# Further probability buffers, and other places for the low parts, clears and projection splits, in a two-block attention kernel

### Which function is being tuned?

```python
x = x + _layernorm(_L0_attn_ref(_layernorm(x, axis=-1), L0_attn_Wq, L0_attn_Wk, L0_attn_Wv, L0_attn_Wo), axis=-1)
x = x + _layernorm(_L0_ffn_ref(_layernorm(x, axis=-1), L0_ffn_router_prob, ...), axis=-1)

def _L0_attn_ref(x, Wq, Wk, Wv, Wo):          # 8 heads of 64, causal, rotary q and k
    q, k = apply_rope(q), apply_rope(k)
    scores = jnp.einsum('bhqd,bhkd->bhqk', q, k) * scale
    scores = jnp.where(causal[None, None], scores, jnp.asarray(-jnp.inf, dtype=scores.dtype))
    attn = jnp.einsum('bhqk,bhkd->bhqd', jax.nn.softmax(scores, axis=-1), v)
    return attn.transpose(0, 2, 1, 3).reshape(b, t, H * D) @ Wo.T

def _L0_ffn_ref(x, ...):                      # 8 heads of 16, not causal
    for e in range(e_cnt):                    # a quarter of the tokens each
        xe = x[:, e * n:(e + 1) * n, :]
        xn = _layernorm(xe, norm_w, norm_b)
        m = d // 2 ** e                       # uses only the first 128, 64, 32, 16 features
        xm = xn[..., :m]
        qs.append(jnp.einsum('bnm,dm->bnd', xm, q_w[:, :m]) + q_b)   # k and v alike
    ...
    attn = jax.nn.softmax(jnp.einsum('bhqd,bhkd->bhqk', q, k) * scale, axis=-1)
    attn_out = jnp.einsum('bhqk,bhkd->bhqd', attn, v)
    ...                                       # narrow output projections, plus x
```

### What was edited?

Slots for exponentials: a unit takes the slot whose last use lies furthest back among those that are open. Besides the 6 slots of "probs" there are now the 4 of the dead sums, 4 in dead tables (two halves of "rope", two buffers of "rtmp") and 4 in "ot"; each set opens at a unit of its own and once its last reader is done. "joined" gets its own memory. The low parts of four weight splits are computed by GpSimd (new semaphore low_done) and no longer by VectorE. Each clear of 128 x 4096 is issued as 8 clears, one for each head. For the projections of the second block ScalarE writes both the value (for q scaled by a factor, with a bias scaled likewise) and the high part from PSUM, and VectorE only makes the low part; its copy and its scaling, tensor_scalar from rqk to rtmp, are gone. The two masks are zeroed ahead of VectorE's other work. The number of warming matmuls at the start is 9 in place of 14. The scheduler's durations, its priorities and three constants are replaced, so that the order of items on every engine is another.

```diff
-WARM = 14
+WARM = 9
...
+SUM_SLOTS, TURN_SLOTS, OUT_SLOTS = 4, 4, 4
+
+
+def opened(slot):
+
+    if slot < NP:
+        return 0
+    if slot < NP + SUM_SLOTS:
+        return len(UNITS1) + 4 * HT
+    if slot < NP + SUM_SLOTS + TURN_SLOTS:
+        return UNIT_AT["unit1", STEPS - 2, 0, 0]
+    return UNIT_AT["unit2", 0, 1, 0, 0, 0]
+
+
 def slots():
 
-
-
-
-    at, before, holder = [], [], {}
+    at, before, last = [], [], {}
     for u in range(len(UNITS)):
-        v = u - LAST_BLOCK
-        at.append(u % NP if v < 0 else (v + LAST_BLOCK % NP) % (NP + SUM_SLOTS))
-        before.append(holder.get(at[u]))
-        holder[at[u]] = u
+        free = [k for k in range(NP + SUM_SLOTS + TURN_SLOTS + OUT_SLOTS) if u >= opened(k)]
+        slot = min(free, key=lambda k: last.get(k, -1))
+        at.append(slot)
+        before.append(last.get(slot))
+        last[slot] = u
     return at, before
 
 
-SUM_SLOTS = 4
-LAST_BLOCK = len(UNITS) - 4 * HT
 SLOT_OF, BEFORE_IN_SLOT = slots()
 
 
-def sums_before(u):
-
-    if u >= LAST_BLOCK and SLOT_OF[u] >= NP and BEFORE_IN_SLOT[u] is None:
-        return STEPS - 2 + (SLOT_OF[u] - NP) // 2
-    return None
+def opened_by(u):
+
+    slot = SLOT_OF[u] - NP
+    if slot < 0 or BEFORE_IN_SLOT[u] is not None:
+        return None
+    if slot < SUM_SLOTS:
+        return ("sum1", STEPS - 2 + slot // 2), "P"
+    if slot < SUM_SLOTS + TURN_SLOTS:
+        return ROTS[-1], "G"
+    return ("oproj", 1), "P"
...
+    if k == "wsplit" and item[1]:
+        return "AG"
...
 PULL = {
...
 }
-SLACK, RESERVED, STAY = 0.89, 0, 463.3
+SLACK, RESERVED, STAY = 1.35, 0, 424.0
...
-        low2 = rtmp[:, 0].rearrange("p x t -> p (x t)")
...
-        joined = rope[:, 1, 0:2 * HT * 4 * (D2 + 1)].rearrange("p (b t h d) -> p b t h d", b=2, t=HT, h=4)
+        joined = sb("joined", [P, 2, HT, 4, D2 + 1])
...
+        def slot(u):
+
+            k = SLOT_OF[u]
+            if k < NP + SUM_SLOTS:
+                return probs[:, k, :]
+            k -= NP + SUM_SLOTS
+            if k < TURN_SLOTS:
+                return rope[:, 1, k * HALF:(k + 1) * HALF] if k < 2 else rtmp[:, k - 2].rearrange("p x t -> p (x t)")
+            return ot[:, k - TURN_SLOTS, :]
...
-                    pe.wait_ge(vec_done, after("vec_done", WSPLITS[-1]))
+                    pe.wait_ge(low_done, after("low_done", WSPLITS[-1]))
...
-                    pe.wait_ge(vec_done, max(after("vec_done", ("y0T", c)), after("vec_done", WSPLITS[p])))
+                    pe.wait_ge(vec_done, after_all("vec_done", [("y0T", c)] + ([] if p else [WSPLITS[0]])))
+                    if p:
+                        pe.wait_ge(low_done, after("low_done", WSPLITS[p]))
...
+                if opened_by(u) is not None:
+
+                    last, _ = opened_by(u)
+                    if last[0] == "rot":
+                        act.wait_ge(rope_done, after("rope_done", last))
+                    else:
+                        act.wait_ge(m_ready, after("m_ready", last))
...
-                nc.scalar.activation(probs[:, SLOT_OF[u], c0:c1], bank_of(item)[:, c0:c1], ACT.Exp,
+                nc.scalar.activation(slot(u)[:, c0:c1], bank_of(item)[:, c0:c1], ACT.Exp,
                                      scale=SCALE1 if item[0] == "unit1" else SCALE2).then_inc(exp_done, 1)
...
                     act.wait_ge(vec_done, after("vec_done", SLOTTED[n - 2]))
+                    act.wait_ge(*copied(SLOTTED[n - 2]))
+                    act.wait_ge(rope_done, after("rope_done", ROTS[-1]))
+                    act.wait_ge(v2_set, 3)
                     wi = "qk".index(w)
-                    nc.scalar.activation(rqk[:, n % 2, :], m[:, :], ACT.Identity,
-                                         bias=b2d_sb[:, wi, g:g + 1]).then_inc(evac_done, 1)
+                    bias = b2d_sb[:, wi, g:g + 1]
+                    if w == "q":
+                        nc.scalar.activation(rqk[:, n % 2, :], m[:, :], ACT.Identity, scale=parts[:, 0:1],
+                                             bias=b2low[:, g:g + 1])
+                    else:
+                        nc.scalar.activation(rqk[:, n % 2, :], m[:, :], ACT.Identity, bias=bias)
+                    nc.scalar.activation(hilo[:, n % 2, 0, :], m[:, :], ACT.Identity, bias=bias).then_inc(evac_done, 1)
...
+            def wsplit(item):
+                hi, w, lo = weights_of(item[1])
+                pool.wait_ge(evac_done, after("evac_done", item))
+                add(lo, w, hi.bitcast(F32), ALU.subtract).then_inc(low_done, 1)
...
-                nc.gpsimd.memset(x.bitcast(F32), 0.0).then_inc(cleared, 1)
+                for h in range(H2):
+                    nc.gpsimd.memset(x[:, h].bitcast(F32), 0.0).then_inc(cleared, 1)
...
+                pool.wait_ge(w_loaded, 16 * WEIGHTS)
+                add(b2low[:], b2d_sb[:, 0, :], parts[:, 0:1].to_broadcast([P, GROUPS]), ALU.mult).then_inc(v2_set, 1)
...
-                    dve.wait_ge(*copied(SLOTTED[n - 2]))
-                    dve.wait_ge(rope_done, after("rope_done", ROTS[-1]))
                     dve.wait_ge(evac_done, after("evac_done", item))
                     r, hi, lo = rqk[:, n % 2, :], hilo[:, n % 2, 0, :], hilo[:, n % 2, 1, :]
-                    high = V.tensor_copy(hi, r)
                     if w == "q":
 
-                        high = V.tensor_scalar(low2[:], r, parts[:, 0:1], None, ALU.mult)
-                    high.then_inc(link, 1)
-                    ch.wait()
-                    if w == "q":
-                        last = V.scalar_tensor_tensor(out=lo, in0=hi.bitcast(F32), scalar=parts[:, 1:2], in1=low2[:],
+                        last = V.scalar_tensor_tensor(out=lo, in0=hi.bitcast(F32), scalar=parts[:, 1:2], in1=r,
                                                       op0=ALU.mult, op1=ALU.add)
                     else:
                         last = V.tensor_tensor(lo, r, hi.bitcast(F32), ALU.subtract)
                 if k == "masks":
...
-                    V.memset(kmask[:].bitcast(F32), 0.0).then_inc(link, 1)
-                    V.memset(qmask[:].bitcast(F32), 0.0)
+                    dve.wait_ge(masks_zeroed, 2)
                     V.tensor_copy(identr[:], ident[:])
-                    ch.wait()
...
+            V.memset(kmask[:].bitcast(F32), 0.0).then_inc(masks_zeroed, 1)
+            V.memset(qmask[:].bitcast(F32), 0.0).then_inc(masks_zeroed, 1)
```

More of the change, by code:

```diff
@@ L206 @@
     "recip": (1.72,), "scale": (0.61,), "oproj": (3.6,), "x1": (0.61,),
-    "xnT": (0.44, 0.68), "proj2": (0.9, 0.6, 1.4, 5.0), "v2p": (0.9, 0.61), "max2": (0.23, 0.6),
+    "xnT": (0.44, 0.68), "proj2": (0.9, 1.1, 0.75, 5.0), "v2p": (0.9, 0.61), "max2": (0.23, 0.6),
     "top2": (0.22, 0.17, 0.5), "oev": (0.49,), "wts": (0.6, 0.2), "o2T": (0.44, 1.1), "aoT": (0.44, 0.49),
-    "resid": (1.6, 0.8), "fproj": (0.9, 0.47), "add": (0.65,), "store": (0.5,), "clear": (3.5, 0.5), "masks": (0.7,),
+    "resid": (1.6, 0.8), "fproj": (0.9, 0.47), "add": (0.65,), "store": (0.5,), "clear": (4.3, 0.5), "masks": (1.0,),
     "consts": (1.3,), "blank": (1.8,), "mark1": (0.5,),
@@ L244, in time_of @@
         return 1.4 if engine == "V" else 2.3 if item[1] == "y" else 1.75
+    if k == "wsplit" and item[1]:
+        return 0.49 if engine == "A" else 1.24
     if k == "norm":
@@ L292, in needs @@
     if k == "V":
-        out["P"].append((WSPLITS[-1], "V"))
+        out["P"].append(last(WSPLITS[-1]))
     if k == "wsplit" and item[1]:
@@ L315, in needs @@
         r, s = ROT_AT[item], SLOT_AT["split", n, w]
-        out["P"] += [(("y0T", half_of(n)), "V"), (("wsplit", pair_of(n)), "V")]
+        out["P"] += [(("y0T", half_of(n)), "V"), last(("wsplit", pair_of(n)))]
         if r:
@@ L329, in needs @@
             out["P"].append((SLOTTED[s - 2], "V"))
+            out["A"] += [(("consts",), "G"), (ROTS[-1], "G")]
             out["S"].append((("clear", item[2], item[1]), "G"))
@@ L332, in needs @@
             old = SLOTTED[s - 2]
-            out["A" if k == "split" else "V"].append((("stack",) + old[1:] if old[0] == "split" else old, "S"))
+            out["A"].append((("stack",) + old[1:] if old[0] == "split" else old, "S"))
         if s:
@@ L353, in needs @@
             out["P"] += [(("proj2", a, "q", h // 4), "S"), (("proj2", b, "k", h // 4), "S")]
+            if b:
+                out["P"].append((("top2", a, 0, h // 4), "S"))
         if k == "top1" and item[1] >= 2:
@@ L367, in needs @@
         if u == NP - 1:
-            out["A"].append((WSPLITS[PAIRS], "V"))
-        if sums_before(u) is not None:
-            out["P"].append((("sum1", sums_before(u)), "P"))
+            out["A"].append(last(WSPLITS[PAIRS]))
+        if opened_by(u) is not None:
+            out["A"].append(opened_by(u))
         if BEFORE_IN_SLOT[u] is not None:
@@ L399, in needs @@
         n = item[1]
-        out["V"] += [(("sum1", n), "P"), (("oproj", 0), "P") if half_of(n) else (WSPLITS[PAIRS - 1], "V")]
```

(51 more changed lines are left out.)

### What does the profiler show before the change?

One profiled execution on the slowest core, in us unless ns is written; L12 is line 12 of the kernel. 1 busy time (PEld: TensorE's weight loads), 2 busy tenths in 40 slices (PEclk: granted clock), 3 DMA queues, 4 the chain that ended last, 5 costly groups with the idle time before them and its releaser, 6 DMA issues.

```text
span 338.6 us, 6642 instructions; the slowest of 8 cores (331.2 to 338.6 us)
## 1 busy us (share of the span) xinstructions
PE 295.7 (87%) x1612; PEld 189.6 (56%) x1612; DVE 246.1 (73%) x442; ACT 151.2 (45%) x299; POOL 147.2 (43%) x186
## 2 busy tenths in 40 slices
PE   3859989999999998919999988969999999999940
PEld 3748776876776856516665563535445444454430
DVE  4585977998978397898573777968879778874332
ACT  2525242332334238203344236526575676666911
POOL 6733457647577589955869944200000000000202
PEclk9978999999999999978999999959999999999975
DMA  5977785564000432603100211033200000000001
GB/s 152 288 106 170 179 191 119 123 159 96 2 2 0 109 79 42 149 5 98 25 0 2 64 28 39 3 93 94 65 2 1 3 1 2 3 0 4 1 31 32
DMA packets 15260, 21.69 MB, mean 64 GB/s; under 512 B 3244, under 2 KB 6764, under 8 KB 15224
## 3 DMA queue, kind: packets, MB, share of 16 engines
q1 hardware_dynamic: 15224, 21.27, 25.9%
HBM read 3.81 MB, written 0.52 MB: 13 GB/s over the span
## 4 chain that ended last, share of the span: by engine, by line
PE 73%; DVE 10%; issue 4%; DMA 3%; ACT 3%; SPq 3%; POOL 2%; DVEq 0%; ACTq 0%; POOLq 0%
PE ring L956 10%; PE ring L1061 9%; PE attn L946 8%; PE attn L972 8%; PE ring L926 6%; PE ring L927 5%; PE ring L1010 5%; PE ring L998 5%; PE ring L1032 2%; DMA steps<-hilo 2%; DVE rtmp L1462 2%; PE ring L989 2%; PE ring L930 2%; PE attn L1087 2%; PE ring L1014 2%
## 5 line engine op out<-in xcount | busy, mean ns | idle before, releaser
L1120 ACT ACTIVATE probs<-ring 128x512 f32<-128x512 f32 (+1 forms) x208 | 108.0, 589 | 82.9 <-PE ring L956 35.1
L1491 DVE TENSOR_REDUCE mx<-ring 128x1 fp32r<-128x512 f32 x128 | 79.5, 683 | 21.0 <-PE ring L1061 20.8
L1242 POOL TENSOR_TENSOR probs<-probs 128x256 f32<-128x256 f32 (+2 forms) x64 | 58.0, 928 | 6.8 <-ACT probs L1120 4.5
L1275 POOL TENSOR_SCALAR var<-moments 128x4 f32<-128x4 f32 x10 | 2.3, 229 | 127.2 <-DVE moments L1367 126.8
L1428 DVE TENSOR_REDUCE mx<-ring 128x1 f32<-128x512 f32 x64 | 33.3, 580 | 7.7 <-PE ring L1010 5.7
L946 PE MATMUL attn<-probs,v 128*64 128x512 f32 (+3 forms) x192 | 35.7, 496 | 0.2 <-ACT probs L1120 0.2
L1255 POOL TENSOR_TENSOR rqk<-rtmp 128x256 f32<-128x256 f32 x32 | 25.6, 810 | 23.6 <-DVE rtmp L1405 22.6
L972 PE MATMUL attn<-probs,v 128*32 128x512 f32 x256 | 33.9, 604 | 1.2 <-ACT probs L1120 1.2
L1442 DVE RECIPROCAL ot<-ring 128x256 f32<-128x256 f32 x16 | 27.5, 1737 | 4.5 <-PE ring L1025 4.5
L1405 DVE TENSOR_TENSOR rtmp<-ring,rope 128x512 f32<-128x512 f32 x32 | 21.3, 682 | 5.6 <-PE ring L998 4.1
L926 PE MATMUL ring<-steps,k 128*128 128x512 f32 (+2 forms) x64 | 24.5, 384 | 0.0
(11 more groups left out here) (131 smaller groups left out, 550.4 us busy)
## 6 DMA issues: line engine op xcount, KB each, us to landing
steps<-hilo SPq DMA_DIRECT2D x24, 256.0 KB, 3.8
steps<-hilo SPq DMA_DIRECT2D x24, 128.0 KB, 3.6
k<-hilo SPq DMA_DIRECT2D x8, 256.0 KB, 3.6
steps<-hilo SPq DMA_DIRECT2D x32, 64.0 KB, 2.0
rope<-rope_in_dram SPq DMA_DIRECT2D x2, 512.0 KB, 8.3
k<-hilo SPq DMA_DIRECT2D x8, 128.0 KB, 3.6
k<-hilo SPq DMA_DIRECT2D x16, 64.0 KB, 2.0
qs<-hilo SPq DMA_DIRECT2D x16, 64.0 KB, 2.0
```

The costliest lines, as they stand in the source:

```text
L1120: nc.scalar.activation(probs[:, SLOT_OF[u], c0:c1], bank_of(item)[:, c0:c1], ACT.Exp, scale=SCALE1 if item[0] == "unit1" else SCALE2).then ...
L1242: add(a[:, q0:], a[:, q0:], probs[:, SLOT_OF[u], c0:c0 + HALF - q0], ALU.add).then_inc(sum_done, 1)
L1491: last = V.tensor_reduce(mx2[:, a, b, HT * h + qb:HT * h + qb + 1], m[:, :], AX_X, ALU.max)
```

### How long did it take before?

| what | us |
|---|---|
| time, median of 3 runs (range) | 341.47 (339.23 to 341.94) |
| profiled execution | 340.36 |
| span of its slowest core, core 5 | 338.6 |
| spans of all cores | 331.2 to 338.6 |
| TensorE busy (PE) | 295.7 (87%) |
| VectorE busy (DVE) | 246.1 (73%) |
| ScalarE busy (ACT) | 151.2 (45%) |
| GpSimd busy (POOL) | 147.2 (43%) |
| mean granted TensorE clock, core 5 | 0.945 |

### What happened to the run time?

Run time went up by 1.5%.

The changed kernel took 345.64 us (median of 4 runs, 344.87 to 346.51) against 340.62 us for the kernel before beside it (4 runs, 339.23 to 341.94): a ratio of 1.0149, 95% interval 1.0095 to 1.0202. It is slower by 1.5%. On another chip the unaltered changed kernel took 347.25 us against 341.3 us (ratio 1.0185, interval 1.0147 to 1.0222), so the loss repeats.

A forecast was written before the change was run, and what follows sets the result against it. The prediction took TensorE to bound the kernel, busy 295.7 of core 5's 338.6 us. Its terms, -7.4 - 1 - 1 + 1, gave about -8.5 us and a forecast of 333 us, 8 times in 10 between 326 and 339.5.

The forecast's parts named there:

- The stall that goes: VectorE's projection scaling, held up by two GpSimd clears while TensorE waited 7.1 us, goes: slowest core down 7.4 us.
- nothing new would stand in the place of the stall: The sum had no term for new waits from the new order; the slowest core falls to about core 1's span.
- strongest way to the other side: New waits at the block handover or the start lose the stall's gain: 345 us; slower by over 1% had chance 0.08.
- The warming matmuls: At the start, five of 14 go, 2.2 of 6.29 us, partly lost again in slower first matmuls: -1 us.
- GpSimd's low parts: Value matmuls waited 3.6 us for the last low part, and GpSimd is slower at it than VectorE: +1 us.
- VectorE's lighter load: VectorE loses eight copies, three more scalings and four low parts, 7.6 us together, mostly off the chain: -1 us.
- the buffers: More slots for exponentials give little, since TensorE waited hardly at all for exponentials; no term in the sum.

### Why was the prediction wrong?

It forecast 333 us (326 to 339.5), faster with a chance of 0.77; the kernel took 345.64 us and is slower by 1.5%. Point by point:

- **The stall that goes (-7.4 us): the mechanism was right, its size was not.** Before, VectorE's scaling of a projection took 7.58, 4.13 or 0.68 us, depending on the core, where a GpSimd clear of 3.5 us, or two, ran at the same time. With the scaling taken off VectorE and the clears cut up, in the order of before, the stretch between the two output projections took 81.3 to 83.0 us on all cores, in place of 82.7 to 87.5. But the prediction took 7.4 us, the whole difference between the spans of the slowest core (7.58 us) and the fastest (0.68 us), for the price of the stall. Of these, 3.2 us were there before the first output projection, and the stretch with the stall differs by 4.1 us (87.2 against 83.1); against the 82.4 us that the same core took without the stall, on another chip, it is 4.8. So this term was too large by about 3 us. Nor was the fastest core free of the collision: there the copy behind the scaling took 2.94 us in place of 0.42, and TensorE still waited 2.7 us. This fits the Trainium skill, "SBUF — State Buffer", section "Who interferes with whom": a VectorE tensor_scalar or copy that works from SBUF to SBUF can block against GpSimd on a shared pair of ports, one fully waiting for the other. The trace agrees that it waits in full; where the scaling took 7.58 us it waited through two clears. No run takes the scaling and the long clears apart.
- **The step that failed is that nothing new would stand in the place of the stall.** The prediction priced each part on the chain of before, set the slowest core to where the fastest was, and put the new waits of a new order at nothing in its sum; they were only its "strongest way to the other side", 345 us, and slower by over 1% had a chance of 0.08. That way named the right place, the handover between the blocks, but neither the wait nor its price, so that its 345 us lies near the measured 345.64 is in part luck. The new order put one small DMA, the row of ones for the second block's keys, behind a maxima row and eight copies in SyncE's queue. TensorE waited 5.8 to 6.0 us for it on every core, then ran in part at half clock. **This is the main cause of the outcome:** with that one DMA moved ahead, and nothing else changed, the kernel took 337.55 us in place of 344.33 us on the same chip (both with 14 warming matmuls), and went from 1.1% slower than the kernel before to 1.1% faster. The scheduler's list of needs had no entry that binds those maxima to that row. It could have been read from the code: TensorE waits for the row, and the needs do not name it.
- **The warming matmuls (-1 us): wrong sign in this order.** The prediction took their length for time on the chain and let it come back in part. Leaving out five left the first rotations' matmuls 0.21 us apart and not 0.12. With 14 put back the changed kernel took 344.33 in place of 347.25 us on one chip, 2.9 us less. So the term was about +2.9, not -1, for the changed kernel; with all parts in the order of before, 9 warming matmuls left the stretch up to the first output projection at 108.3 us, against 108.6 with 14. The Trainium skill, "TensorE: Matmul & The Clock Gate", section "What's actually happening", gives the two rates, 1.2 and 2.4 GHz. An estimate from that page's rates for 256 columns is 0.21 and 0.11 us. The trace agrees, with 0.21 and 0.12 us.
- **GpSimd's low parts (+1 us): not seen.** One such low part took 1.28 us on GpSimd and 0.69 on VectorE, but TensorE's wait for that of the value weights was 3.3 to 3.6 us before and 0.4 to 1.5 us after, by core (0.9 to 2.2 with 14 warming matmuls). It started at 18.7 us on the slowest core and not at 22.2, and other waits stand ahead of it, so only that this wait did not grow is shown.
- **VectorE's lighter load (-1 us) and the buffers (about 0): not separated.** The stretch after the second output projection is 3.5 us shorter after (137.4 against 140.9), but the one between the two output projections is 4.4 us longer even with the row of ones moved ahead (87.0 us, against 82.6 us with only the splits from PSUM and the clears by head in the order of before). Both can come from one thing, 16 maxima of the second block that moved from the last stretch to the middle one. No run takes this apart from the lighter load and the buffers.
- **Left out of the sum: where the new wait of the split sits.** ScalarE must now wait for the hilo buffer's stacking before it writes the high part, and everything behind it in its order waits too. With the splits from PSUM and the clears by head put into the kernel before, and its order kept, the stretch after the second output projection took 148.5 us against 140.9, TensorE waited 6.1 to 6.8 us behind that write, and the kernel took 344.76 us. So these parts needed a new order, and even the right size for the stall would have failed without one.

With the row moved ahead and 14 warming matmuls the kernel took 337.55 us, still 4.5 us above the 333 predicted. About 3 us of that are the stall, priced at 7.4 and worth 4.1 to 4.8. What holds the rest was not tried; the largest waits of TensorE past the start on its slowest core are 3.1 us behind a maximum, 3.0 us for stacking and 2.2 us behind other maxima.

### What carries over to other kernels?

Where a scheduler makes the order, every wait in the code has to stand in its list of needs; one that is missing is met by luck, and the next change of the order loses the luck. Ask of each change that reorders: which small transfer stands in an in-order queue behind something that waits? And when a wait is moved from one engine to another, price what stands behind it there and not the wait itself.

A spread of spans between cores that run the same program is a reading of its own: before, 4.1 us of a spread of 7.4 came from a collision that hit some cores harder than others. Cut the spans at marks before pricing it: the other 3.2 us lay ahead of the collision and did not go with it. And the fastest core is not by that an undisturbed one; here the collision had held it too, in another instruction.

### What did the runs show of the hardware?

- In the kernel before one VectorE scaling of 128 x 512 took 0.48 us alone and, beside two back-to-back GpSimd clears, 0.68 us (three cores), 4.13 (three) or 7.58 (two), in one execution of one program. Where it took 0.68 or 4.13 us, the next copy (CAST) took 2.94 or 2.95 us; where it took 7.58 us, that copy took 0.42. So one clear was waited out on three cores and both on five, by one VectorE instruction or by two. On every one of the eight cores the scaling is recorded as starting 0.33 to 0.34 us ahead of the first clear, so its start does not tell which it will be. The clears fit this: one took 3.79 us where a VectorE scaling or copy ended 0.34 or 0.35 us after the clear's recorded start, and 3.51 or 3.52 us where none did. With eight short clears for each and no such scaling this was gone; which of the two did it was not tried. Core 6 and core 2 of the kernel before (timeline, VectorE and then GpSimd):

```profile
139.50 0.68 DVE L1462 TENSOR_SCALAR rtmp<-rqk,parts 128x512 f32<-128x512 f32 x1
...
140.96 2.95 DVE L1459 CAST hilo<-rqk 128x512 fp32r<-128x512 f32 x1
...
139.83 3.79 POOL L1267 MEMSET k<- 128x4096 f32 x1
143.57 3.79 POOL L1267 MEMSET qs<- 128x4096 f32 x1
```

```profile
139.03 4.13 DVE L1462 TENSOR_SCALAR rtmp<-rqk,parts 128x512 f32<-128x512 f32 x1
...
143.95 2.94 DVE L1459 CAST hilo<-rqk 128x512 fp32r<-128x512 f32 x1
...
139.37 3.52 POOL L1267 MEMSET k<- 128x4096 f32 x1
142.82 3.79 POOL L1267 MEMSET qs<- 128x4096 f32 x1
```

The other outcome, both clears waited out by the scaling, is core 5's: its clears took 3.52 and 3.51 us and its scaling 7.58 us.
- Eight clears of 128 x 512 in a row took 3.79 us, one of 128 x 4096 undisturbed 3.51 us: cutting it up cost 0.28 us. Two later clears in a row took 6.97 us whole and 7.52 us cut up.
